# VectorE's order in odd steps: the splits of hT and xc ahead of adding h, and the masks without GpSimd's shift

## The chip, the cores and the metric

One core of a Trainium2 chip runs the whole program. The metric is the device time in microseconds of one execution, the median over the runs shown. The five engines that matter are TensorE (PE, with its weight loads PEld), VectorE (DVE), ScalarE (ACT), GpSimd (POOL) and SyncE (SP, which issues nearly all DMAs). Each has its own instruction order, written out by hand, and they meet only at semaphores.

## The reference, cut to what matters

The input is x, 32 graphs of 256 nodes and 128 features, and adj, 32 matrices of 256 x 256. Two layers, each on a layer norm and with a residual:

```python
# layer 0
h = max(layernorm(x), 0)
d = adj.sum(axis=1) ** -0.5
x = x + (d * adj * d) @ (h @ weight) + bias
# layer 1
h = max(layernorm(x), 0)
c = relu(bn1(conv1x1(h)));  c = bn2(conv17(c))
x_conv = relu(c + h)                         # "xc" in the kernel
s = h @ w_se.T + b_se                        # 3 features
A = exp(-|s_n - s_m|^2) * adj;  msg = relu(h @ w_msg.T + b_msg)
x_nmp = A @ msg                              # "nmp" in the kernel
r, z = sigmoid(gates of x_conv, x_nmp and h)
n = tanh(gi_n + r * gh_n)
x = x + (1 - z) * n + z * h
```

The kernel makes A as `edges`: the exponential (`kern`, by ScalarE) times the copied adjacency tiles (`adjT`), by VectorE's masks.

## The kernel before, in words

The graphs are handled in 16 pairs; a pair's 4 node tiles give operands of 128 x 512. To keep float32 accuracy a product is made of three matmuls on split operands: high part times high part, high times low, low times high (`product`, lines 330 to 332). ScalarE rounds the high part (`hT_hi`, `xc_hi`, `nmp_hi`), and VectorE subtracts it from the exact value to give the low part: `split_h` (line 933, writes hT_lo), `split_xc` (line 1020, writes xc_lo), `split_nmp` (line 1025, writes nmp_lo).

The work is a software pipeline over steps h. In step h an engine works on pair h (convolution front, distances, messages), pair h + 1 (layer 0's aggregation and the second layer norm), pair h + 2 (loads and first layer norm), pair n = h - 2 (gates) and pair h - 3 (output). `sweep` writes steps 2 and 3 out, runs 4 to 11 in a loop of four, and writes 12 to 16 out. The 17-tap convolution is shared between the pairs of an even and an odd step, so steps differ: in odd steps TensorE runs `own_conv` (line 402) and VectorE then adds h into it (`add_h`, line 1036, twice, on banks 0 and 1 of PSUM). In even steps TensorE runs `shared_conv` (line 430), which waits halfway for `own_added`, the semaphore that add_h raises. `join` (line 1062) puts own and shared parts together into `cr`, whose relu is xc.

TensorE's order in a step: `first_conv`, message inputs (line 377), the aggregation of pair h + 1 (line 343), convolution pieces with transposes, projection (line 353) and distances between them, `transpose_h` (line 359), then for pair n the products into ps_ghn, ps_r and ps_gin, `messages` (line 465), then the products into ps_z, which share a PSUM bank with the transposed h and wait for hT_lo_ready of pair h + 1, and at last the nine matmuls with xc. The product into ps_gin waits for half_ghn_ready (ScalarE, line 848), since it reuses that bank.

```python
if exists(h + 1):
    pe.wait_ge(hT_lo_ready, h + 2)
product(ps_z, weight(WHH + z), hp, True, False)
```

VectorE's order in a step is that of its `step` function, shown below: output of pair h - 3, distance operands (lines 950 to 966), residual and statistics of pair h + 1 (`combine_rows`), statistics of pair h + 2's input, the masks (`mask`, line 1016, twice: kern times adjT), `combine_x`, join, add_h in odd steps, and the three splits. The statistics of combine_rows go to GpSimd, `root_x1`: rstd1 (line 1268, a power) and shift1 (line 1270). GpSimd then runs `bias_x` (xb, line 1263), in odd steps `split_sums` (sums_lo, line 1305), and `root_x` (roots, scale and shift of pair h + 2; lines 1253 to 1259). ScalarE normalises with shift1 (`norm_x1`, line 732), copies the adjacency tiles (line 659), relus transposed h into hT_hi, makes half_ghn (line 848), relus into hT (line 851), makes xc_hi (line 695), h0 (line 665) and nmp_hi (line 740). In odd steps of the kernel before, VectorE waits for shift1_ready of pair h + 1 ahead of the masks.

Of the kernel before, what the change touches and what calls it, by code (L numbers as in the profile page):

```python
# [51 lines left out]
def build_program(nc, x, adj, small_in, front_in, taps_in, gates_in, y):  # L52
# [31 lines left out]
    with ExitStack() as ctx:  # L84
# [3 lines left out]
        def sem(name):  # L88
            return ctx.enter_context(nc.semaphore(name))
# [141 lines left out]
        cr_ready, xc_lo_ready, nmp_lo_ready = sem("cr_ready"), sem("xc_lo_ready"), sem("nmp_lo_ready")  # L231
# [3 lines left out]
        rstd1_ready, shift1_ready, hT_lo_ready, c1_lo_ready = sem("rstd1_ready"), sem("shift1_ready"), sem("hT_lo_ready"), sem("c1_lo_ready")  # L235
# [25 lines left out]
        def exists(n):  # L261

            return not isinstance(n, int) or 0 <= n < PAIRS

        def is_first(n):
            return isinstance(n, int) and n == 0
# [623 lines left out]
        def _(dve):  # L890
# [55 lines left out]
            def distance_operands(n):  # L946

                k = 7 * n
                dve.wait_ge(msg_done, n + 1)
                dve.tensor_tensor(feats[:].rearrange("p (b t) f -> p b t f", b=2), ps_ms_tiles[:, :, :, P:MS],  # L950
                                  bse.unsqueeze(1).unsqueeze(1).broadcast_to([P, 2, 2, FEATS]),
                                  ALU.add).then_inc(k_node_ready, 1)
                dve.wait_ge(k_node_ready, k + 1)
                dve.tensor_copy(left_right_hi, feats[:].unsqueeze(2).unsqueeze(2)
                                .broadcast_to([P, TILES, 2, 2, FEATS])).then_inc(k_node_ready, 1)
                dve.tensor_tensor(feats_sq[:], feats[:], feats[:], ALU.mult).then_inc(k_node_ready, 1)
                dve.wait_ge(k_node_ready, k + 3)
                dve.tensor_tensor(left_right_lo, feats[:].unsqueeze(2).broadcast_to([P, TILES, 2, FEATS]),
                                  k_node[:, :, 0:FEATS].bitcast(F32).unsqueeze(2).broadcast_to([P, TILES, 2, FEATS]),
                                  ALU.subtract).then_inc(k_node_ready, 1)  # L960
                dve.tensor_reduce(norm_sq[:], feats_sq[:], mybir.AxisListType.X, ALU.add).then_inc(k_node_ready, 1)
                dve.wait_ge(k_node_ready, k + 5)
                both = norm_sq[:].unsqueeze(2).broadcast_to([P, TILES, 2])
                dve.tensor_scalar(left_right_sq_hi, both, -0.5, None, ALU.mult).then_inc(k_node_ready, 1)
                dve.wait_ge(k_node_ready, k + 6)
                dve.scalar_tensor_tensor(out=left_right_sq_lo, in0=both, scalar=-0.5,  # L966
                                         in1=left_right_sq_hi.bitcast(F32),
                                         op0=ALU.mult, op1=ALU.subtract).then_inc(k_node_ready, 1)
# [21 lines left out]
            def h_share(n, d):  # L990

                dve.wait_ge(tanh_z_ready, n + 1)
                dve.scalar_tensor_tensor(out=h_part[:], in0=tanh_z[:], scalar=1.0, in1=hT[:, d],
                                         op0=ALU.add, op1=ALU.mult).then_inc(h_part_ready, 1)

            def mix(n):

                dve.wait_ge(n_ready, n + 1)
                dve.scalar_tensor_tensor(out=n_part[:], in0=tanh_z[:], scalar=1.0, in1=n_gate[:],
                                         op0=ALU.subtract, op1=ALU.mult).then_inc(n_part_ready, 1)  # L1000
                dve.wait_ge(n_part_ready, n + 1)
                dve.wait_ge(h_part_ready, n + 1)
                dve.tensor_tensor(yT[:], h_part[:], n_part[:], ALU.subtract).then_inc(yT_ready, 1)

            def finish(n, q, d):

                dve.wait_ge(yT_done, n + 1)
                dve.wait_ge(y_stored[q], loads_of(n, q))
                dve.scalar_tensor_tensor(out=OUT[q][:], in0=ps_yT.rearrange("p (t d) -> p t d", t=TILES), scalar=0.5,
                                         in1=RES[d][:], op0=ALU.mult, op1=ALU.add).then_inc(out_ready, 1)  # L1010
# [7 lines left out]
            def split_xc(n):  # L1018
                dve.wait_ge(xc_hi_ready, n + 1)
                dve.scalar_tensor_tensor(out=xc_lo[:], in0=cr, scalar=0.0, in1=xc_hi[:].bitcast(F32),  # L1020
                                         op0=ALU.max, op1=ALU.subtract).then_inc(xc_lo_ready, 1)

            def split_nmp(n, q):
                dve.wait_ge(nmp_hi_ready, n + 1)
                dve.tensor_tensor(nmp_lo[q][:], ps_nmp, nmp_hi[q][:].bitcast(F32), ALU.subtract).then_inc(nmp_lo_ready, 1)  # L1025
# [7 lines left out]
            def add_h(h, d, p):  # L1033

                dve.wait_ge(own_done, h + p)
                dve.scalar_tensor_tensor(out=own[:, p], in0=ps_own[p].rearrange("p (r c) -> p r c", r=2), scalar=bn_scale[:, 1:2],  # L1036
                                         in1=hT[:, d - 1:d + 1].rearrange("p q (c r f) -> p f r (q c)", r=2, f=2)[:, p],
                                         op0=ALU.mult, op1=ALU.add).then_inc(own_added, 1)
# [27 lines left out]
            def measure_rows(n, d):  # L1066
                dve.wait_ge(x1_ready, n + 1)
                measure(RES[d][:], stats1, stats1_ready)

            def combine_rows(n):  # L1070
                combine(n, stats1, parts1, mean1, -1, power1[:], stats1_ready)
# [86 lines left out]
            def step(h, d):  # L1158
                q = d % 2
                n = h - 2  # L1160
                if is_first(n):
                    split_nmp(1, 1)
                if exists(h - 3):
                    h_share(h - 3, (d + 1) % 4)
                    mix(h - 3)
                if exists(h):
                    distance_operands(h)
                if exists(h - 3):
                    finish(h - 3, 1 - q, (d + 1) % 4)
                if exists(h):  # L1170
                    message_bias(h)
                if exists(h + 1):
                    if exists(h - 3):
                        dve.wait_ge(out_ready, h - 2)
                    residual0(h + 1, 1 - q, (d + 1) % 4)
                    measure_rows(h + 1, (d + 1) % 4)
                    combine_rows(h + 1)
                if q == 0 and exists(n):
                    add_own_t(h)
                if q == 1 and exists(h + 2):  # L1180
                    measure_x(h + 2, q)
                if q == 0 and exists(h + 2):
                    measure_x(h + 2, q)
                if q == 1 and exists(h + 1):
                    dve.wait_ge(shift1_ready, h + 2)
                if exists(h):
                    mask(h, d)
                if exists(h + 2):
                    combine_x(h + 2)
                if q == 1 and exists(n):  # L1190
                    join(h - 1, n, 1)
                if q == 1 and exists(h):
                    if exists(n):
                        dve.wait_ge(cr_ready, n + 1)
                    add_h(h, d, 0)
                    add_h(h, d, 1)
                if q == 0 and exists(n):
                    add_shared(h)
                    join(h, n, 0)
                if exists(h + 1):  # L1200
                    split_h(h + 1, (d + 1) % 4)
                if exists(n):
                    split_xc(n)
                if exists(h):
                    split_nmp(h, q)
                if exists(n) and not exists(h):
                    dve.wait_ge(xc_lo_ready, LAST)
                    join(PAIRS, LAST, 1)
                if exists(n):
                    dve.wait_ge(half_ghn_ready, n + 1)  # L1210
                    dve.wait_ge(tanh_r_ready, n + 1)
                    dve.scalar_tensor_tensor(out=rg[:], in0=tanh_r[:], scalar=1.0, in1=half_ghn[:],
                                             op0=ALU.add, op1=ALU.mult).then_inc(rg_ready, 1)
                    dve.wait_ge(rg_ready, n + 1)
                    dve.wait_ge(gin_done, n + 1)
                    dve.tensor_tensor(n_in[:], ps_gin, rg[:], ALU.add).then_inc(n_in_ready, 1)
# [202 lines left out]
```

## Time and profile before

| | |
|---|---|
| median of 3 runs | 386.84 us (384.94 to 387.23) |
| the profiled execution | 386.16 us |
| its span | 384.4 us |
| mean granted TensorE clock | 0.987 |
| PE busy | 363.0 us (94%) |
| PEld busy | 328.2 us (85%) |
| DVE busy | 295.5 us (77%) |
| ACT busy | 258.1 us (67%) |
| POOL busy | 170.6 us (44%) |

Busy is the time in which an engine has an instruction under way. The clock is a share of the full clock. Times in the timelines are microseconds from the span's start.

### The profile page before, as it was taken

Reading aid. Unit: us, or ns where it says so; the run is one execution under the profiler, and the core shown is the slowest. Engines: PE = TensorE matmul, PEld = TensorE weight load, DVE = VectorE, ACT = ScalarE, POOL = GpSimd, SP = SyncE. Lnnn points to the kernel's source line nnn. Section 1 sums busy time; section 2 is a strip of 40 time slices with the busy share of each in tenths; the row PEclk is TensorE's granted clock in tenths of the full one; section 3 lists DMA queues with packets and bytes.
Section 4 is the critical chain, followed back from the end, with each engine's and each line's share of the span. In section 5 each row is a group of like instructions: output and inputs, shape, how many; then the busy total and the mean of one; then the engine's idle time right before and its main releaser. Section 6 shows DMA issues by size and latency. Waiting matters only on the chain.

```text
span 384.4 us, 6984 instructions
## 1 busy us (share of the span) xinstructions
PE 363.0 (94%) x2301; PEld 328.2 (85%) x2301; DVE 295.5 (77%) x782; ACT 258.1 (67%) x578; POOL 170.6 (44%) x190
## 2 busy tenths in 40 slices
PE   5858999999999999999999999999999999999997
PEld 5647889897998979898898979898898979888986
DVE  5697888589795879589795879589795879466675
ACT  4678986768596766858597766867687666562342
POOL 3774877346251826337161825437162734131000
PEclk9878999999999999999999999999999999999999
DMA  7612002030030303011030303021030000000001
GB/s 284 199 58 84 0 3 84 0 107 5 13 99 0 111 0 113 1 68 43 0 109 0 109 0 109 0 61 48 2 110 0 29 3 28 2 28 2 27 2 55
DMA packets 9963, 19.16 MB, mean 50 GB/s; under 512 B 1104, under 2 KB 1616, under 8 KB 9808
## 3 DMA queue, kind: packets, MB, share of 16 engines
q1 hardware_dynamic: 9648, 18.36, 14.2%
q10 hardware_dynamic: 288, 0.47, 0.4%
q8 instruction: 14, 0.23, 0.3%
q14 instruction: 13, 0.11, 0.1%
HBM read 14.62 MB, written 4.19 MB: 49 GB/s over the span
## 4 chain that ended last, share of the span: by engine, by line
PE 66%; DVE 18%; issue 5%; ACT 4%; POOL 3%; DMA 2%; SPq 0%; DVEq 0%; ACTq 0%; POOLq 0%
PE psum L430 16%; PE psum L330 8%; PE psum L331 8%; PE psum L332 8%; PE psum L343 7%; PE psum L465 5%; PE psum L377 4%; DVE stretch_b L1036 3%; PE psum L402 3%; DVE kern L1016 3%; POOL rstd L1268 2%; PE psum L353 2%; DVE RES L926 2%; DMA X<-in_x 2%; DVE stats L894 2%
## 5 line engine op out<-in xcount | busy, mean ns | idle before, releaser
L1297 POOL TENSOR_TENSOR c_lo<-c,c_hi 128x512 fp32r<-128x512 f32 x16 | 26.1, 1634 | 98.3 <-DVE k_node L966 98.3
L1253 POOL TENSOR_TENSOR roots<-powers,minus_half 128x8 f32<-128x8 f32 x16 | 30.5, 1907 | 28.1 <-ACT adjT L659 13.7
L1016 DVE TENSOR_TENSOR kern<-kern,adjT 128x512 f32<-128x512 f32 x32 | 37.1, 1200 | 7.3 <-POOL shift L1270 4.2
L1025 DVE TENSOR_TENSOR nmp_lo<-psum,nmp_hi 128x512 fp32r<-128x512 f32 x16 | 11.1, 691 | 38.6 <-ACT nmp_hi L740 38.5
L1305 POOL TENSOR_TENSOR sums_lo<-sums,sums_hi 128x650 fp32r<-128x650 f32 x16 | 26.3, 1645 | 26.0 <-ACT sums_hi L690 26.0
L343 PE MATMUL psum<-adjT,h 128*128 128x256 f32 x128 | 33.6, 409 | 3.7 <-ACT h L665 3.7
L330 PE MATMUL psum<-hT_hi,w_hi 128*128 128x512 f32 (+1 forms) x65 | 28.9, 445 | 4.5 <-DVE hT_lo L933 4.5
L665 ACT ACTIVATE h<-X,shift,scale 128x128 f32<-128x128 f32 x64 | 26.6, 482 | 7.9 <-POOL shift L1259 7.9
L716 ACT ACTIVATE kL<-psum 32x256 fp32r<-32x256 f32 x32 | 12.0, 375 | 29.0 <-PE psum L445 28.6
L343 PEld LDWEIGHTS psum<-adjT,h 128*128 128x128 f32 x128 | 25.2, 208 | 7.2 <-ACT adjT L659 3.9
L465 PE MATMUL psum<-kern,msg 128*128 128x256 f32 x128 | 30.3, 379 | 0.0
L430 PE MATMUL psum<-sums_hi,w_lo 128*128 128x256 f32 x168 | 29.8, 288 | 0.0
L430 PE MATMUL psum<-sums_lo,w_hi 128*128 128x256 f32 x168 | 28.6, 288 | 0.0
L430 PE MATMUL psum<-sums_hi,w_hi 128*128 128x256 f32 x168 | 28.2, 292 | 0.3 <-issue 0.3
L659 ACT ACTIVATE adjT<-ADJ 128x256 f32<-128x256 f32 x64 | 25.8, 407 | 4.1 <-DMA ADJ<-in_adj 2.1
L465 PEld LDWEIGHTS psum<-kern,msg 128*128 128x128 f32 x128 | 24.1, 189 | 3.8
L402 PE MATMUL psum<-c_hi,w_hi 128*128 128x256 f32 x160 | 25.6, 300 | 0.7 <-ACT c_hi L703 0.7
L331 PE MATMUL psum<-hT_hi,w_lo 128*128 128x512 f32 (+1 forms) x65 | 25.5, 393 | 0.0
L332 PE MATMUL psum<-hT_lo,w_hi 128*128 128x512 f32 (+1 forms) x65 | 25.5, 393 | 0.0
L1268 POOL TENSOR_TENSOR rstd<-power,minus_half 128x4 f32<-128x4 f32 x16 | 18.3, 1142 | 15.3 <-DVE power L909 15.3
L430 PEld LDWEIGHTS psum<-sums_hi,w_hi 128*128 128x128 f32 x168 | 23.5, 189 | 1.1 <-issue 0.7
L740 ACT ACTIVATE nmp_hi<-psum 128x512 fp32r<-128x512 f32 x16 | 9.6, 598 | 21.6 <-PE psum L332 21.1
(161 smaller groups left out, 1072.4 us busy)
## 6 DMA issues: line engine op xcount, KB each, us to landing
ADJ<-in_adj SPq DMA_DIRECT2D x32, 256.0 KB, 3.3
X<-in_x SPq DMA_DIRECT2D x15, 256.0 KB, 3.6
out_y<-stretch_a SPq DMA_DIRECT2D x15, 256.0 KB, 2.1
stretch_a<-in_taps SPq DMA_DIRECT2D x1, 1088.0 KB, 7.5
gates_f<-in_gates SPq DMA_DIRECT2D x1, 576.0 KB, 5.0
X<-in_x ACTq DMA_DIRECT2D x1, 256.0 KB, 2.8
out_y<-stretch_a SPq DMA_DIRECT2D x2, 128.0 KB, 1.8
small<-in_small ACTq DMA_DIRECT2D x1, 200.5 KB, 4.2
```

The lines of the kernel that those rows point to most:

```text
L330: pe.matmul(out, lh, rh, start=first, stop=False)
L331: pe.matmul(out, ll, rh, start=False, stop=False)
L332: return pe.matmul(out, lh, rl, start=False, stop=last)
L343: last = pe.matmul(out[:, b * N:(b + 1) * N], h0[:, b * NT + mt, :], adjT[d][:, b, mt, :], start=mt == 0, stop=mt == NT - 1)
L402: last = pe.matmul(ps_own[p][:, z * N:(z + 1) * N].rearrange("p (g j) -> p g j", g=4), w(w_lo if part == 1 else w_hi, OWN + ((z * 2 + p) * ...
L430: last = pe.matmul(out.rearrange("p (g j) -> p g j", g=4), w(w_lo if part == 1 else w_hi, at + t * P), sums_parts[part == 2][:, signal, :, ...
L465: last = pe.matmul(ps_nmp[:, b * N:(b + 1) * N], msg[:, b * NT + mt, :], edges[:, b, mt, :], start=mt == 0, stop=mt == NT - 1)
L665: last = act.activation(h0[:, t, :], X[q][:, t, :], ACT.Relu, scale=scale0[:, t:t + 1], bias=shift0[:, t:t + 1])
L1016: dve.tensor_tensor(edges[:, b], kern[:, b], adjT[d][:, b], ALU.mult).then_inc(edges_ready, 1)
L1253: pool.tensor_tensor(roots0[q][:], powers0[:], minus_half[:], ALU.pow).then_inc(roots0_ready, 1)
L1297: pool.tensor_tensor(c1_lo[:, :, 2 * q:2 * q + 2, 2:2 + QPH], c1[q][:, :, C1PAD:C1PAD + N].rearrange("p b (j f) -> p f b j", f=4), c1_hi[: ...
L1305: pool.tensor_tensor(sums_lo[:, :, 2 * q:2 * q + 2, 1:SROW], sums[:, :, :, 0:SROW - 1], sums_hi[:, :, 2 * q:2 * q + 2, 1:SROW].bitcast(F32 ...
```

## The change

In VectorE's step function the wait of odd steps on shift1_ready ahead of the masks is taken out. The two add_h, with the wait on cr_ready before them, move from ahead of split_h to behind split_xc. The even steps, other engines and all operations stay as they are.

```diff
                 if q == 0 and exists(h + 2):
                     measure_x(h + 2, q)
-                if q == 1 and exists(h + 1):
-                    dve.wait_ge(shift1_ready, h + 2)
                 if exists(h):
                     mask(h, d)
                 if exists(h + 2):
                     combine_x(h + 2)
                 if q == 1 and exists(n):
                     join(h - 1, n, 1)
-                if q == 1 and exists(h):
-                    if exists(n):
-                        dve.wait_ge(cr_ready, n + 1)
-                    add_h(h, d, 0)
-                    add_h(h, d, 1)
                 if q == 0 and exists(n):
                     add_shared(h)
                     join(h, n, 0)
                 if exists(h + 1):
                     split_h(h + 1, (d + 1) % 4)
                 if exists(n):
                     split_xc(n)
+                if q == 1 and exists(h):
+                    if exists(n):
+                        dve.wait_ge(cr_ready, n + 1)
+                    add_h(h, d, 0)
+                    add_h(h, d, 1)
                 if exists(h):
                     split_nmp(h, q)
```

## Rows read from the trace of the kernel before

**Rows 1.** TensorE's waits: line waited for, us in total, times, longest.
```profile
PE psum L330 <- DVE hT_lo L933: 4.5, 6, 0.8
```

**Rows 2.** Busy by stretch, messages to message inputs, even steps: stretch, length, engines, clock.
```profile
158.63:164.55 5.92, 5.92 (x28) 4.91 (x26) 2.35 (x4) 3.82 (x8) 1.47 (x1) 1.00 0.00 0
...
sum 41.46, PE 41.46 PEld 34.34 DVE 16.48 ACT 25.29 POOL 10.30; mean PE 5.92 PEld 4.91 DVE 2.35 ACT 3.61 POOL 1.47
```

**Rows 3.** The same stretch of six odd steps, columns as in rows 2.
```profile
136.15:143.07 6.92, 6.19 (x28) 4.82 (x26) 4.92 (x7) 3.84 (x8) 1.53 (x3) 1.00 0.00 0
...
sum 41.60, PE 37.12 PEld 28.92 DVE 29.64 ACT 23.16 POOL 9.24; mean PE 6.19 PEld 4.82 DVE 4.94 ACT 3.86 POOL 1.54
```

**Rows 4.** Timeline of TensorE, h = 5, then h = 6: start us, us, instruction.
```profile
135.46 0.39 PE L330 MATMUL psum<-nmp_hi,w_hi 128*128 128x512 f32 x1
...
136.15 1.89 PE L465 MATMUL psum<-kern,msg 128*128 128x256 f32 x8
138.77 0.50 PE L330 MATMUL psum<-hT_hi,w_hi 128*128 128x512 f32 x1 [0.73 <-DVE hT_lo L933]
...
140.27 0.40 PE L330 MATMUL psum<-xc_hi,w_hi 128*128 128x512 f32 x1
...
143.96 1.89 PE L343 MATMUL psum<-adjT,h 128*128 128x256 f32 x8
...
160.16 0.58 PE L330 MATMUL psum<-hT_hi,w_hi 128*128 128x512 f32 x1
```

**Rows 5.** Timeline of VectorE, h = 5 and the start of h = 6.
```profile
130.65 3.53 DVE L1016 TENSOR_TENSOR kern<-kern,adjT 128x512 f32<-128x512 f32 x2 [0.73 <-POOL shift L1270]
...
134.80 1.08 DVE L1062 TENSOR_TENSOR stretch_b<-stretch_b 128x512 f32<-128x512 f32 x1
135.92 2.19 DVE L1036 SCALAR_TENSOR_TENSOR stretch_b<-psum,bn_scale,hT 128x512 f32<-128x512 f32 x2
138.03 0.69 DVE L933 SCALAR_TENSOR_TENSOR hT_lo<-psum,hT_hi 128x512 fp32r<-128x512 f32 x1
138.63 0.68 DVE L1020 SCALAR_TENSOR_TENSOR xc_lo<-stretch_b,xc_hi 128x512 fp32r<-128x512 f32 x1
141.16 0.69 DVE L1025 TENSOR_TENSOR nmp_lo<-psum,nmp_hi 128x512 fp32r<-128x512 f32 x1 [1.85 <-ACT nmp_hi L740]
...
142.69 0.69 DVE L1216 TENSOR_TENSOR stretch_a<-psum,stretch_a 128x512 f32<-128x512 f32 x1
```

**Rows 6.** Timeline of ScalarE, h = 5.
```profile
130.21 0.75 ACT L690 ACTIVATE sums_hi<-sums 128x650 fp32r<-128x650 f32 x1
...
134.47 0.68 ACT L848 ACTIVATE stretch_a<-psum,gate_bias 128x512 f32<-128x512 f32 x1
135.04 0.59 ACT L851 ACTIVATE hT<-psum 128x512 f32<-128x512 f32 x1
...
137.87 1.65 ACT L665 ACTIVATE h<-X,shift,scale 128x128 f32<-128x128 f32 x4 [1.31 <-POOL shift L1259]
140.53 0.60 ACT L740 ACTIVATE nmp_hi<-psum 128x512 fp32r<-128x512 f32 x1 [1.02 <-PE psum L332]
```

**Rows 7.** The chain of waits, at the second mask of h = 5: start us, us, what.
```profile
132.23 1.95 DVE kern L1016
```

**Rows 8.** Timeline of GpSimd, h = 5, and roots of h = 6.
```profile
129.22 1.02 POOL L1268 TENSOR_TENSOR rstd<-power,minus_half 128x4 f32<-128x4 f32 x1 [0.85 <-DVE power L909]
130.32 0.20 POOL L1270 TENSOR_TENSOR shift<-mean,rstd 128x4 f32<-128x4 f32 x1
130.47 1.29 POOL L1263 TENSOR_TENSOR xb<-X,small 128x512 f32<-128x512 f32 x1
131.72 1.92 POOL L1305 TENSOR_TENSOR sums_lo<-sums,sums_hi 128x650 fp32r<-128x650 f32 x1
135.05 2.23 POOL L1253 TENSOR_TENSOR roots<-powers,minus_half 128x8 f32<-128x8 f32 x1 [1.41 <-DVE powers L909]
...
156.13 1.65 POOL L1253 TENSOR_TENSOR roots<-powers,minus_half 128x8 f32<-128x8 f32 x1 [2.31 <-ACT adjT L659]
```

**Rows 9.** Timeline of VectorE, the join of h = 6.
```profile
156.43 1.08 DVE L1062 TENSOR_TENSOR stretch_b<-stretch_b 128x512 f32<-128x512 f32 x1
```

## The prediction

> **What bounds the kernel now.** I read the waits of TensorE first, then the busy time by stretch, then the timelines of the four engines over one odd step (h = 5), with an even step (h = 6) as the control. After the start-up one wait of TensorE keeps coming back: a product (line 330) waits for VectorE's hT_lo (line 933), six times [rows 1]. Every other matmul stretch of an even step is solid: between the start of the messages (line 465) and the next step's message inputs (line 377) TensorE is busy for 5.92 us of 5.92 at a granted clock of 1.00, and seven such stretches sum to 41.46 us, 5.92 each [rows 2]. The same work in the odd steps takes 6.91 to 6.98 us, with six stretches summing to 41.60 us [rows 3]. The loss is therefore 41.60 - 6 x 5.92 = 6.08 us, 1.01 us for each of h = 3, 5, 7, 9, 11 and 13. I trust this more than the listed idle time (4.5 us), because it compares starts with starts, while the ends of matmuls are modelled. So TensorE is the bound, and what it loses in odd steps is this one wait.
>
> In h = 5 the messages start at 136.15. In the even step the product behind them starts 1.53 us later, so here it would want hT_lo at 137.68; it starts at 138.77 [rows 2, 4]. VectorE runs the join (134.80), both add_h (135.92, 2.19 us for the pair), and only then split_h, 138.03 to 138.72 [rows 5]. What split_h reads was there long before: ScalarE's relu into hT ended at 135.04 + 0.59 = 135.63 [rows 6].
>
> **The change, part by part.**
>
> *split_h ahead of add_h.* The join ends at 134.80 + 1.08 = 135.88, after hT at 135.63. split_h then runs about 135.9 to 136.6, against a need at 137.68, so 1.1 us is to spare and the stall goes. Gain: 1.01 us in each of six steps, 6.08 us together. Nothing depends here on the join becoming earlier.
>
> *split_xc ahead of add_h.* ScalarE's xc_hi starts behind the join and hT, near 135.9, and split_xc needs its result; with 0.6 to 0.7 us for each it runs about 136.6 to 137.3. TensorE's first product with xc stands at 140.27 before, and at 139.26 with the stall gone [rows 4]. No gain and no cost.
>
> *add_h moves back by two instructions.* It has no new wait: the wait on cr_ready goes with it, and split_xc has by then waited for more. The pair lasts 2.19 us and runs about 137.3 to 139.5. Behind it on VectorE's queue stands split_nmp, which waited for ScalarE's nmp_hi until 141.16 and will want to start a microsecond earlier, at 140.15 [rows 5]. That idle stretch hides the pair with 0.6 us left; without it each microsecond past 140.15 would go into tanh(r)'s consumer and n_in. Those who wait for add_h itself are the shared convolution halfway through the next step, many microseconds away. In h = 15 there is no split_h, and TensorE doesn't stall in its stretch either, so I put it at nothing.
>
> *The mask no longer waits for shift1.* VectorE sat idle 0.73 us before its first mask [rows 5], so the masks can start at 129.92. I cost this edit at nothing as a gain: split_h already has its slack, and messages start 2 us after the masks end (130.65 + 3.53 = 134.18 against 136.15). What it may cost is the interesting part. The masks and GpSimd's work hinder each other: the pair of masks lasts 3.53 us, and the second alone is on record for 1.95 us from 132.23 [rows 5, 7]. GpSimd's xb runs 130.47 to 131.76 and sums_lo 131.72 to 133.64 [rows 8]. The second mask ends 0.54 us after sums_lo does, so a mask by itself takes about 0.55 us and the rest was waiting for GpSimd. The other way round, GpSimd's roots take 2.23 us where VectorE is in its join as they start, and 1.65 us in the even step, 0.58 us less [rows 5, 8, 9]. Now the first mask would start at 129.92, in the middle of GpSimd's rstd (129.22 to 130.24), and shift1 (130.32, 0.20 us) would meet it or the second mask.
>
> The Trainium skill, "SBUF — State Buffer", section "Who interferes with whom", speaks against this edit: a VectorE instruction with two SBUF inputs and a GpSimd instruction that reads SBUF exclude each other, and whichever issues first blocks the other until it finishes. The odd step's rows agree with that. The even step's do not wholly: roots started at 156.13, the join followed at 156.43 and still took its usual 1.08 us [rows 8, 9].
>
> From the rows, then: the first mask runs 129.92 to about 130.5, since a GpSimd power that has already begun didn't delay the join. Shift1 is late by 0.0 to 0.3 us, and gets its turn between the masks as sums_lo did. ScalarE is in its split of sums until 130.21 + 0.75 = 130.96 anyway [rows 6], and began the normalisation at 130.85, so it loses at most 0.1 us. Behind that, in ScalarE's order, stands half_ghn, done at 134.47 + 0.68 = 135.15, and the product that waits for it starts at 135.46 [rows 4, 6]: 0.3 us of slack. Cost: nothing. Its bounds: 0 from below (a gain is excluded, as TensorE waits for neither mask nor shift), from above the two rivals below. If the mask were kept off by rstd until 130.24, as the skill's rule would have it, shift1 would end near 131.0 and ScalarE would lose 0.15 us, still inside the slack, and the sum would stay.
>
> **Sum.** The profiled execution took 386.16 us, 0.68 below the median of 386.84 and 1.22 above the fastest run, 384.94. 386.16 - 6.08 = 380.08; with a third of the median's 0.68 added, since the profiled execution lies between the runs, I forecast 380.3 us.
>
> **Rivals.**
>
> *A, as summed*, 380.3, chance 0.70.
>
> *B, shift1 waits for both masks.* For it: the masks follow each other closely, and rstd's write may come late too. Then shift1 ends at 129.92 + 2 x 0.55 + 0.2 = 131.2, the normalisation starts 0.45 us late, half_ghn is done at 135.60, and TensorE waits some 0.2 us for it, six times: 380.08 + 1.2 = 381.3. Against it: sums_lo got in between two masks. Chance 0.12.
>
> *C, GpSimd's later work slides.* The masks push xb, sums_lo and roots back by up to 1 us. ScalarE's h0 (line 665), which waited for shift0 until 137.87, would end at 140.5 instead of 139.5, where nmp_hi wants to start at 140.53 - 1.01 = 139.52 [rows 6]. n_in would end at 142.69 + 0.69 - 1.01 + 0.99 = 143.36, and the aggregation that needs its bank is due at 143.96 - 1.01 = 142.95 [rows 4, 5]: 0.45 us, six times, 382.8. For it: the slack of h0 vanishes exactly with the stall. Against: GpSimd's total work is the same and the masks are done sooner. Chance 0.08; a further 0.06 that some such wait eats more and the time stays within 1%.
>
> *D, slower.* If GpSimd isn't let in until VectorE has gone through masks, the six small operations of combine_x (0.7 us) and the join, shift1 ends at 129.92 + 1.1 + 0.7 + 1.08 + 0.2 = 133.0. The normalisation is 2.2 us late, half_ghn ends at 137.35, and TensorE waits 1.9 us instead of 1.01: six times 0.9 more, 391.6. It decides from the point where shift1 ends after 132.1 (the 0.3 of slack and the 1.01 used up). Against it stands the same wedged sums_lo. Chance 0.04.
>
> **Range and chances.** Within 1% (3.9 us) is what a measurement of this kernel can't tell from no change; faster means below 383.0. A, B and half of the spread of C lie there: 0.87. Same 0.09, slower 0.04. The range goes from 378.8 (the fastest run less 6.08) to 383.0 (C's time and a little), which leaves out D and the worst of C.
>
> **What would show it.** No wait of line 330 for line 933 in odd steps, and 5.92 us from messages to message inputs in all of them. Split_h near 136, add_h directly ahead of an idle stretch before split_nmp. For B: the idle time of ScalarE before the normalisation (line 732), and a wait of line 330 for half_ghn (line 848). C: a wait of line 343, or h0 directly against nmp_hi on ScalarE. The prediction falls if TensorE's stretch stays near 6.9 us with another releaser named, or if the own convolution's end, ahead of the transposes, moves late.

## The result, and the profile after

The changed kernel takes 380.64 us (median of 6 runs, 380.36 to 381.23) against 386.92 us (6 runs, 384.94 to 387.42) for the kernel before: a ratio of 0.985, 95% interval 0.982 to 0.987. That is 6.3 us less. The forecast was 380.3 us, in a range of 378.8 to 383.0. The profiled execution took 380.37 us, with a span of 378.6.

The list of TensorE's waits in the changed kernel (line waited for, us in total, times, longest) begins with those of the start-up. Line 330, which headed it before [rows 1], isn't in it any more:

```profile
PE psum L343 <- ACT h L665: 3.6, 1, 3.6
PE psum L359 <- ACT xn L732: 3.4, 2, 2.9
...
PE psum L402 <- ACT c_hi L703: 0.7, 1, 0.7
```

The busy time by stretch, from messages to message inputs in the six odd steps (stretch, length, then PE, PEld, DVE, ACT, POOL busy, granted clock, DMA), answers to rows 3:

```profile
135.42:141.33 5.91, 5.91 (x27) 4.90 (x26) 4.65 (x7) 3.44 (x7) 0.98 (x3) 1.00 0.00 0
...
sum 35.46, PE 35.46 PEld 29.39 DVE 27.89 ACT 20.62 POOL 5.87; mean PE 5.91 PEld 4.90 DVE 4.65 ACT 3.44 POOL 0.98
```

The six stretches went from 41.60 to 35.46 us, 6.14 us less. That is the whole difference of the two executions behind the start-up: from the first of these stretches to the end of the span it is 384.4 - 92.52 = 291.88 us before and 378.6 - 92.86 = 285.74 us after, again 6.14. In the stretch itself TensorE is now busy without a gap. The start-up happened to take 0.34 us longer in the profiled execution of the changed kernel, which is why the spans differ by 5.8 only.

VectorE's timeline in h = 5 (start us, us, instruction), which answers to rows 5. Step h = 5 stands 0.73 us earlier here:

```profile
129.14 1.30 DVE L1016 TENSOR_TENSOR kern<-kern,adjT 128x512 f32<-128x512 f32 x2
130.36 1.26 DVE L900 TENSOR_TENSOR parts<-stats 128x8 f32<-128x8 f32 x1
131.53 0.16 DVE L901 TENSOR_TENSOR parts<-stats 128x4 f32<-128x4 f32 x1
131.72 1.34 DVE L903 TENSOR_SCALAR mean<-parts 128x4 f32<-128x4 f32 x1
...
133.33 1.10 DVE L1062 TENSOR_TENSOR stretch_b<-stretch_b 128x512 f32<-128x512 f32 x1
134.93 0.69 DVE L933 SCALAR_TENSOR_TENSOR hT_lo<-psum,hT_hi 128x512 fp32r<-128x512 f32 x1 [0.50 <-ACT hT L851]
135.54 0.68 DVE L1020 SCALAR_TENSOR_TENSOR xc_lo<-stretch_b,xc_hi 128x512 fp32r<-128x512 f32 x1
136.13 2.18 DVE L1036 SCALAR_TENSOR_TENSOR stretch_b<-psum,bn_scale,hT 128x512 f32<-128x512 f32 x2
139.42 0.69 DVE L1025 TENSOR_TENSOR nmp_lo<-psum,nmp_hi 128x512 fp32r<-128x512 f32 x1 [1.11 <-ACT nmp_hi L740]
```

GpSimd's in the same step, which answers to rows 8 (lines behind the edit are numbered two lower):

```profile
128.49 1.02 POOL L1266 TENSOR_TENSOR rstd<-power,minus_half 128x4 f32<-128x4 f32 x1 [0.86 <-DVE power L909]
129.59 0.31 POOL L1268 TENSOR_TENSOR shift<-mean,rstd 128x4 f32<-128x4 f32 x1
129.85 1.74 POOL L1261 TENSOR_TENSOR xb<-X,small 128x512 f32<-128x512 f32 x1
131.55 1.48 POOL L1303 TENSOR_TENSOR sums_lo<-sums,sums_hi 128x650 fp32r<-128x650 f32 x1
133.57 2.23 POOL L1251 TENSOR_TENSOR roots<-powers,minus_half 128x8 f32<-128x8 f32 x1 [0.54 <-DVE powers L909]
```

Three things are to be seen. hT_lo is ready at 135.62, where the product that waits for it starts at 136.96. add_h lies in front of 1.11 us of idle time. And the two masks take 1.30 us, not 3.53, but most of what they save comes back right behind them. Two small operations that otherwise take 0.17 us take 1.26 and 1.34 us, the one until xb ends (131.59), the other until sums_lo ends (133.03). The first mask started at 129.14, in the middle of GpSimd's rstd (128.49 to 129.51), and wasn't held up: the pair took 0.65 us each.

### The profile page after: what moved, and what is told of

Same layout as the page of the kernel before. It is cut to its first block, busy times and chain, and to the rows that moved or that the text cites. A ratio compares the mean times of both kernels' runs of the same rounds, so it can differ in the third digit from the quotient of the medians.

```text
span 378.6 us, 6982 instructions
## 1 busy us (share of the span) xinstructions
PE 361.4 (95%) x2301; PEld 328.7 (87%) x2301; DVE 295.2 (78%) x782; ACT 257.4 (68%) x578; POOL 172.6 (46%) x190
## 3 DMA queue, kind: packets, MB, share of 16 engines
HBM read 14.62 MB, written 4.19 MB: 50 GB/s over the span
## 4 chain that ended last, share of the span: by engine, by line
PE 87%; ACT 4%; DVE 3%; DMA 2%; POOL 2%; issue 1%; SPq 0%; ACTq 0%; POOLq 0%; DVEq 0%
PE psum L430 16%; PE psum L402 14%; PE psum L331 10%; PE psum L332 10%; PE psum L330 10%; PE psum L465 7%; PE psum L343 7%; PE psum L377 4%; PE psum L353 3%; DMA X<-in_x 2%; PE psum L359 2%; PE psum L365 2%; PE psum L455 2%; ACT xn L732 1%; PE psum L445 1%
## 5 line engine op out<-in xcount | busy, mean ns | idle before, releaser
L1303 POOL TENSOR_TENSOR sums_lo<-sums,sums_hi 128x650 fp32r<-128x650 f32 x16 | 23.7, 1482 | 26.0 <-ACT sums_hi L690 26.0
L1016 DVE TENSOR_TENSOR kern<-kern,adjT 128x512 f32<-128x512 f32 x32 | 23.4, 772 | 3.2 <-ACT kern L726 3.2
L430 PEld LDWEIGHTS psum<-sums_hi,w_lo 128*128 128x128 f32 x168 | 24.0, 189 | 0.0
```

The costliest lines, as they stand in the source:

```text
L430: last = pe.matmul(out.rearrange("p (g j) -> p g j", g=4), w(w_lo if part == 1 else w_hi, at + t * P), sums_parts[part == 2][:, signal, :, ...
L1303: pool.tensor_tensor(sums_lo[:, :, 2 * q:2 * q + 2, 1:SROW], sums[:, :, :, 0:SROW - 1], sums_hi[:, :, 2 * q:2 * q + 2, 1:SROW].bitcast(F32 ...
```

## The experiments

Each expectation was on record before its run. The kernel before took 386.82 us beside the order alone, the masks alone, split_xc left behind and xb out of the way; 386.72 us beside add_h without its cover and the three runs with a late shift1; and 387.16 us beside the last two.

**The order alone.**

```diff
+                if q == 1 and exists(h + 1):
+                    dve.wait_ge(shift1_ready, h + 2)
                 if exists(h):
                     mask(h, d)
```

> The changed kernel with the wait on shift1 ahead of the odd masks put back: only the order of the splits and add_h differs from the kernel before. Theory (the order alone removes the stall, because split_h starts at the end of the join whatever the masks do): all of the gain, 380.3 to 381.0 us, TensorE's stretch from messages to message inputs 5.92 us in odd steps, masks still 3.5 us a pair. Rival (the gain came from the masks starting 0.73 us earlier): the stall stays at 0.7 to 1.0 us in each of six steps, 385 to 387 us.

380.90 us, ratio 0.985 (0.983 to 0.986), as much as the full change. VectorE's timeline in h = 5 of this kernel:

```profile
130.75 3.54 DVE L1016 TENSOR_TENSOR kern<-kern,adjT 128x512 f32<-128x512 f32 x2 [0.73 <-POOL shift L1270]
...
134.91 1.08 DVE L1062 TENSOR_TENSOR stretch_b<-stretch_b 128x512 f32<-128x512 f32 x1
135.84 0.67 DVE L933 SCALAR_TENSOR_TENSOR hT_lo<-psum,hT_hi 128x512 fp32r<-128x512 f32 x1
```

The masks are as late and as long as ever, and split_h follows directly on the join. hT_lo is done at 136.51. The messages start at 136.26 here, so the product wants it at 137.8, and the stretch is 5.91 us. The order is enough.

**The masks alone.**

```diff
-                if q == 1 and exists(h + 1):
-                    dve.wait_ge(shift1_ready, h + 2)
```

> The kernel before with only the wait on shift1 taken out; add_h stays ahead of the splits. Theory (VectorE's wait on GpSimd ahead of the masks is 0.73 us of the chain that ends in split_h, so it ends 0.73 us earlier of the 1.01 us that it was late): the stall shrinks to about 0.3 us in each of six steps, 382.0 to 383.0 us. Rival one (as the prediction costed it: nothing by itself, as the time saved by the masks is lost to GpSimd's port): 386.5 to 387.3 us. Rival two (the masks alone would have been enough): below 381.2 us.

381.89 us, ratio 0.988 (0.986 to 0.990): 4.9 us of the 6.3. By stretch, in the odd steps:

```profile
135.16:141.36 6.20, 6.19 (x27) 4.82 (x26) 4.20 (x7) 3.43 (x7) 0.78 (x3) 1.00 0.00 0
...
sum 37.03, PE 37.02 PEld 28.93 DVE 25.06 ACT 20.59 POOL 4.64; mean PE 6.17 PEld 4.82 DVE 4.18 ACT 3.43 POOL 0.77
```

VectorE's timeline in h = 5 of this kernel:

```profile
128.89 1.29 DVE L1016 TENSOR_TENSOR kern<-kern,adjT 128x512 f32<-128x512 f32 x2
...
133.08 1.10 DVE L1062 TENSOR_TENSOR stretch_b<-stretch_b 128x512 f32<-128x512 f32 x1
134.21 2.20 DVE L1036 SCALAR_TENSOR_TENSOR stretch_b<-psum,bn_scale,hT 128x512 f32<-128x512 f32 x2
136.30 0.71 DVE L933 SCALAR_TENSOR_TENSOR hT_lo<-psum,hT_hi 128x512 fp32r<-128x512 f32 x1
```

The stretches keep (37.03 - 35.46) / 6 = 0.26 us of stall each, where the kernel before had 1.02. The 0.73 us that VectorE no longer waits for shift1 reach split_h whole: it starts 1.14 us after the messages instead of 1.88. They don't come as shorter masks, since the time lost to GpSimd comes a little later in the chain, but it is no more than it was: from the first mask to the join it is 4.19 us here and 4.15 us before. The two edits overlap. Each alone brings 4.9 or 5.9 us, together 6.3.

**split_xc left behind add_h.**

```diff
-                if exists(n):
-                    split_xc(n)
                 if q == 1 and exists(h):
                     ...
                     add_h(h, d, 0)
                     add_h(h, d, 1)
+                if exists(n):
+                    split_xc(n)
```

> The changed kernel with split_xc put back behind add_h: the order is split_h, add_h, add_h, split_xc. Theory (xc_lo is due at 138.5 in the trace of the changed kernel's step h = 5, and add_h moved ahead makes it ready about 135.6 + 2.2 + 0.7 = 138.4, so it is just in time or up to 0.2 us late): 380.5 to 382.0 us. Rival (the move of split_xc matters as much as that of split_h): over 383 us.

380.07 us (379.04 to 380.78), ratio 0.984 (0.982 to 0.985). It isn't slower than the full change. In the profiled execution, the fastest of the four, nearly all of the difference lies in the start-up: the messages of h = 3 begin at 91.51, 1.35 us earlier than in the changed kernel's, while the six stretches sum to 35.49 us against 35.46. xc_lo came at 136.96 and just made it, as these weight loads, ahead of the matmul with xc at 137.19, show:

```profile
136.72 0.19 PEld L332 LDWEIGHTS psum<-nmp_lo,w_hi 128*128 128x128 f32 x1
137.08 0.19 PEld L330 LDWEIGHTS psum<-xc_hi,w_hi 128*128 128x128 f32 x1 [0.17 <-issue]
```

The load comes 0.36 us after the one before it instead of 0.23, and the matmul isn't late. So only split_h had to move, but with split_xc behind add_h nothing is left to spare.

**add_h without its cover.**

```diff
                 if exists(h):
                     split_nmp(h, q)
+                if q == 1 and exists(h):
+                    if exists(n):
+                        dve.wait_ge(cr_ready, n + 1)
+                    add_h(h, d, 0)
+                    add_h(h, d, 1)
```

with the same lines taken out ahead of split_nmp.

> The changed kernel with add_h (and its wait) moved one place further back, behind split_nmp, so that the idle stretch ahead of split_nmp doesn't hide it. Theory (add_h is free only because of that idle stretch; behind it the 2.19 us delay rg and n_in, for which TensorE's aggregation has about 0.5 us of slack): 1.6 to 1.8 us lost in each of six or seven odd steps, 390.5 to 393.5 us, slower than the kernel before. Rival (add_h costs nothing wherever it stands behind split_h): 380.3 to 381.5 us.

392.05 us, ratio 1.015 (1.010 to 1.019): slower than the kernel before. TensorE's waits begin with a new line, the aggregation waiting for n_in:

```profile
PE psum L343 <- DVE stretch_a L1214: 7.9, 6, 1.4
PE psum L343 <- ACT h L665: 3.7, 1, 3.7
...
PE psum L365 <- DVE stretch_a L1003: 1.3, 1, 1.3
```

One place further back the pair of add_h costs 11.4 us more than the full change by the medians. Start against start, the stretch from the message inputs of an odd step to the distances of the next step takes 9.26 to 9.47 us in six steps, against 7.82 in the changed kernel: 1.6 us each, 9.4 us together. A seventh loss of 1.6 us stands behind the messages of h = 15, where a transpose (line 365) waits: from there to the end of the span it is 33.64 us against 32.08. So an odd step loses 1.6 us, seven times. That is what the idle stretch ahead of split_nmp is worth.

**xb out of the way.**

```diff
-                if exists(h + 2):
+                if q == 0 and exists(h + 2):
                     bias_x(h + 2, q)
                 ...
                     root_x(h + 2, q)
+                if q == 1 and exists(h + 2):
+                    bias_x(h + 2, q)
```

> The changed kernel with GpSimd's xb moved behind its roots, scale and shift in odd steps. Theory (VectorE instructions with two SBUF inputs and GpSimd instructions that read SBUF exclude each other for the whole instruction): GpSimd goes from shift1 straight to sums_lo, so one of the two VectorE operations that took 1.26 and 1.34 us in combine_x falls back to 0.17 us, and combine_x ends about 1.2 us earlier; the join then ends before roots starts, and roots takes 1.65 us, not 2.23. The time stays at 380.3 to 381.0 us, since TensorE waits for none of it. Rival (the long small operations are slow for another reason, such as a shared rate): both stay over 0.8 us, or both shrink a little.

380.48 us, ratio 0.984 (0.982 to 0.986), the same as the full change. VectorE in h = 5 of this kernel, then GpSimd:

```profile
130.04 1.46 DVE L900 TENSOR_TENSOR parts<-stats 128x8 f32<-128x8 f32 x1
131.43 0.15 DVE L901 TENSOR_TENSOR parts<-stats 128x4 f32<-128x4 f32 x1
131.61 0.17 DVE L903 TENSOR_SCALAR mean<-parts 128x4 f32<-128x4 f32 x1
...
130.00 1.47 POOL L1303 TENSOR_TENSOR sums_lo<-sums,sums_hi 128x650 fp32r<-128x650 f32 x1 [0.42 <-ACT sums_hi L690]
133.13 1.64 POOL L1251 TENSOR_TENSOR roots<-powers,minus_half 128x8 f32<-128x8 f32 x1 [1.65 <-ACT adjT L659]
```

One of the two long operations is gone and the other ends with sums_lo (131.47), and roots takes 1.64 us. The join starts 1.0 us earlier in the step, not the 1.2 us that I expected. One operation back at 0.17 us, and a roots that starts as the join ends and takes its short time, both point to exclusion, not to a shared rate. TensorE gains nothing, since by now it waits for none of this.

**shift1 made late.** In odd steps GpSimd computes extra powers, whose result isn't used, ahead of rstd1.

```diff
                 pool.wait_ge(stats1_ready, 10 * (n + 1))
+                if extra:
+                    for k in range(1):
+                        pool.tensor_tensor(scratch[:, k, 0:1], power1[:, 0:1], minus_half[:, 0, 0:1], ALU.pow)
```

One element:

> As the run with a power of 4 elements, but of 1 element: shift1 comes 0.4 to 0.6 us later. Theory (0.5 to 0.55 us of slack in all): nothing or next to nothing lost, 380.3 to 381.3 us. Rival (the slack is smaller than the prediction said, so that its case B was near): 381.5 to 383 us.

Four elements:

> The changed kernel with one extra power of 4 elements on GpSimd ahead of rstd1 in odd steps (its result isn't used): shift1 comes about 1.05 us later. Theory (slack of 0.25 us in ScalarE's order ahead of the normalisation, and 0.26 to 0.3 us between half_ghn and the product that waits for it): TensorE loses about 0.5 us in each of six odd steps, 383.2 to 384.2 us, with a wait of line 330 for half_ghn or of line 359 for the normalisation. Rival (the chain through shift1 has no bearing, or much more slack): 380.3 to 381.2 us.

Two times four:

> As the run with a power of 4 elements, but two of them: shift1 comes about 2.1 us later. Theory (each further microsecond behind the slack is lost whole): about 1.55 us lost in each of six odd steps, 389 to 391 us, slower than the kernel before; this is the point from which the prediction's case D decides (1.0 us beyond the slack is where the gain is gone). Rival (some of it is hidden by other work): under 387 us.

382.19, 385.13 and 391.98 us (ratios to the kernel before 0.988, 0.995 and 1.014; intervals 0.985 to 0.992, 0.994 to 0.997 and 1.010 to 1.019). All three are slower than I expected, each by 0.9 or 1.0 us above the upper end of its range. One row by stretch for each, from the distances (line 455 of the kernel before) to the message inputs in h = 5: first the changed kernel, then one, four and two times four elements.

```profile
128.07:141.33 13.26, 13.26 (x78) 11.71 (x77) 11.39 (x23) 10.34 (x26) 7.29 (x7) 1.00 0.12 41
```
```profile
129.26:142.78 13.52, 13.52 (x78) 11.63 (x77) 11.35 (x23) 10.45 (x26) 7.29 (x8) 1.00 0.11 42
```
```profile
128.70:142.74 14.04, 13.65 (x79) 11.64 (x78) 10.25 (x23) 10.46 (x26) 8.46 (x8) 1.00 0.13 42
```
```profile
130.38:145.50 15.12, 13.63 (x79) 11.63 (x78) 9.11 (x23) 10.46 (x26) 8.21 (x9) 1.00 0.13 43
```

The ends of shift1, in the same order of the three:

```profile
131.30 0.39 POOL L1272 TENSOR_TENSOR shift<-mean,rstd 128x4 f32<-128x4 f32 x1
```
```profile
131.40 0.22 POOL L1272 TENSOR_TENSOR shift<-mean,rstd 128x4 f32<-128x4 f32 x1
```
```profile
134.06 0.34 POOL L1272 TENSOR_TENSOR shift<-mean,rstd 128x4 f32<-128x4 f32 x1
```

The stretch grows by 0.26, 0.78 and 1.86 us. Measured from the start of the distances, shift1 ends 1.83 us after it in the changed kernel and 2.43, 2.92 and 4.02 in the three, so it is 0.60, 1.09 and 2.19 us late. The cost is the lateness less 0.33 us in all three, within 0.02. The normalisation itself starts 2.05 us after the distances in the changed kernel and 2.46, 2.96 and 4.06 in the three, so it is 0.41, 0.91 and 2.01 us late: 0.13 to 0.15 us more than each costs. Of the 0.33 us of slack, 0.19 lie in ScalarE's order and 0.14 behind the normalisation, where I had put 0.3.

Why, ScalarE and the weight loads of TensorE show. With one extra element, in h = 5:

```profile
131.72 1.65 ACT L733 ACTIVATE xn<-RES,shift,rstd 128x128 f32<-128x128 f32 x4 [0.29 <-POOL shift L1272]
...
136.07 0.19 PEld L331 LDWEIGHTS psum<-nmp_hi,w_hi 128*128 128x128 f32 x1 [0.33 <-ACT stretch_a L849]
```

In the changed kernel the same weight load starts at 134.49, with its matmul at 134.73, and half_ghn was done at 134.42:

```profile
134.49 0.19 PEld L330 LDWEIGHTS psum<-nmp_hi,w_hi 128*128 128x128 f32 x1
```

The wait stands ahead of the weight load, which runs 0.24 us ahead of the matmul. Measured to the load, half_ghn had 0.07 us of slack, and a load may be about 0.1 us late before its matmul is (the run with split_xc behind add_h). Together that is near the 0.14 us found.

The run with two times four elements also shows, in h = 5, VectorE beside GpSimd's powers, the two extra ones and rstd:

```profile
131.45 1.29 DVE L1017 TENSOR_TENSOR kern<-kern,adjT 128x512 f32<-128x512 f32 x2
...
133.39 1.08 DVE L1063 TENSOR_TENSOR stretch_b<-stretch_b 128x512 f32<-128x512 f32 x1
```
```profile
130.80 2.21 POOL L1269 TENSOR_TENSOR scratch<-power,minus_half 128x4 f32<-128x4 f32 x2 [0.85 <-DVE power L910]
132.98 1.00 POOL L1270 TENSOR_TENSOR rstd<-power,minus_half 128x4 f32<-128x4 f32 x1
```

The masks run wholly under the extra powers and the join starts under rstd, and both take their usual time. VectorE isn't held up here by a power that has begun.

**half_ghn made earlier.** The same two delays, with ScalarE's half_ghn ahead of the relu into hT_hi in odd steps.

```diff
+                if q == 1 and exists(n):
+                    act.wait_ge(ghn_done, n + 1)
+                    act.activation(half_ghn[:], ps_ghn, ACT.Identity, bias=gate_bias[:, 2:3],
+                                   scale=0.5).then_inc(half_ghn_ready, 1)
                 if exists(h + 1):
                     act.wait_ge(hT_done, h + 2)
                     act.activation(hT_hi[:, (d + 1) % 4], ps_hT, ACT.Relu).then_inc(hT_hi_ready, 1)
-                if exists(n):
+                if q == 0 and exists(n):
                     act.wait_ge(ghn_done, n + 1)
                     ...
```

One element:

> The run with one extra power of 1 element (382.19 us, 0.26 us lost in each of six odd steps), with ScalarE making half_ghn one place earlier in odd steps, ahead of the relu into hT_hi. Theory (the late shift1 costs TensorE time through half_ghn alone, because the weight load of the product into ps_gin carries the wait and starts about 0.24 us ahead of its matmul; 0.48 us earlier half_ghn is in time again): 380.3 to 381.2 us. Rival (the time is lost elsewhere, in the transposes or in GpSimd's later work): still 381.8 us or more.

Four elements:

> The run with one extra power of 4 elements (385.13 us, 0.75 us lost in each of six odd steps), with the same earlier half_ghn. Theory (two waits share the loss there: the transposes wait 0.40 us for the normalisation, line 359 of the kernel before, and half_ghn takes the rest): only the wait of the transposes is left, 0.4 to 0.5 us in each of six steps, 382.8 to 383.8 us. Rival (half_ghn has no part in it): 384.7 to 385.5 us.

381.57 us, ratio 0.986 (0.984 to 0.989), and 384.48 us, ratio 0.994 (0.991 to 0.997): both miss what I expected. The stretches tell more than the times, whose intervals overlap with those of the runs without the swap:

```profile
129.23:142.63 13.40, 13.40 (x79) 11.72 (x77) 11.38 (x23) 10.50 (x26) 7.30 (x8) 1.00 0.11 41
```
```profile
127.45:141.34 13.89, 13.48 (x78) 11.71 (x77) 10.26 (x23) 10.49 (x26) 7.92 (x8) 1.00 0.13 42
```

In both, the wait of the weight load for half_ghn is gone, and the stretch is 0.12 and 0.15 us shorter than without the swap (13.52, 14.04). What is left, 0.14 and 0.63 us, lies in the transposes, which come up to or behind the late normalisation. With four elements they are listed with 0.41 us of idle time:

```profile
132.13 0.66 PE L360 MATMUL psum<-ident,xn 128*128 128x128 f32 x4 [0.41 <-ACT xn L733]
```

With one element no idle time is listed at all, and still 0.14 us are gone: the transposes take 0.66 us there instead of 0.60, and what follows starts later. So my theory that half_ghn alone carries the loss fell. It carries 0.12 to 0.15 us in either case, and the transposes the rest. The normalisation is 0.41 and 0.92 us late in these two runs, for a cost of 0.14 and 0.63 us: with half_ghn out of the way the slack behind the normalisation is 0.27 to 0.29 us, twice the 0.14 us found with it in its old place.

## Why the prediction was right, and where it wasn't

- **The size of the stall**, 6.08 us, from starts against starts: the stretches gave back 6.14. The listed idle time (4.5 us) would have been a quarter too small. Measured by medians, the gain is 6.3 us. The level that it was taken off, the profiled execution plus a third of the way to the median, was a guess: off the median of 386.84 it gives 380.8 us, and the result, 380.64, lies between that and the forecast.
- **split_h ahead of add_h removes all of it by itself**: shown by the order alone, 380.90 us. It was forecast at 135.9 to 136.6 with 1.1 us to spare; the order alone has it at 135.84 to 136.51, with 1.3 us to spare.
- **split_xc moves for nothing**: shown, 380.07 us with it left behind.
- **add_h is hidden by the idle time ahead of split_nmp**: shown, and its price without that cover is 11.4 us, 1.6 us in each of seven odd steps. The prediction put 0.6 us behind the pair; with the earlier join it is 1.11, and 0.79 us with the order alone.
- **The masks without their wait cost and bring nothing**: right beside the new order (380.64 against 380.90 us, within the spread of the runs). For the edit by itself it would have been wrong, as it is worth 4.9 us there. The prediction didn't say so, since it only costed the second edit behind the first.
- **What meets shift1**: forecast 0.0 to 0.3 us late. It took 0.31 us instead of 0.20, so about 0.1 us late, and ScalarE didn't wait. As in case A, the first mask wasn't kept off by rstd, and shift1 ended at 129.90, as the first mask gave way to the second. The size of a mask was wrong: 0.55 us was worked out from the overlap with sums_lo, and the pair takes 1.30 us, 0.65 each. That changes nothing in the sum and would make B and D dearer. I had not foreseen that combine_x's small operations would be the ones to wait for xb and sums_lo.
- **The term that was mis-sized** is the slack behind the normalisation: "the product that waits for it starts at 135.46 [rows 4, 6]: 0.3 us of slack". The delayed runs show 0.14 us, because the wait stands ahead of the weight load and not of the matmul. It didn't touch the sum, because shift1 was only 0.1 us late and ScalarE's own order took that up. But it makes case B dearer: 0.45 us of delay for ScalarE would cost 0.31 us in each of six odd steps, 1.9 us and not 1.2. It also brings case D's decision point nearer: the gain is used up when the normalisation is 1.01 + 0.14 = 1.15 us late, not 1.3. The run with two times four elements, 2.01 us late there, was slower than the kernel before: that shows D's price, not its cause, which didn't come. My expectations for the delayed runs carried the same error.
- **Case C** didn't come: xb was 0.45 us longer, but sums_lo no longer had to wait (1.48 us instead of 1.92) and roots started 133.57, 0.75 us earlier in the step than before. Its price was also added up a little high: 143.36 against 142.95 is 0.41 us and not 0.45. Half of C's chance with those of A and B makes 0.86, not 0.87.

Where VectorE met xb and sums_lo, the later operation lasted until the earlier was done. In that the rows of the changed kernel and of the run with xb out of the way agree with the Trainium skill's "SBUF — State Buffer", section "Who interferes with whom", by which whoever issues first holds the ports that the two engines share for the whole instruction. The section also counts tensor_scalar, when its operands meet certain conditions, among the VectorE operations that can take the shared ports; the trace agrees, with line 903 at 1.34 us, until sums_lo ended. For GpSimd's powers the rows differ from the rule, and the measurement decides: masks and joins, with two SBUF inputs, that started under a running power took their usual 1.3 and 1.1 us. The other way round the power does lose time: roots took 2.23 us where it started under the join, and 1.64 us where it started as the join ended. Why a power behaves so isn't shown.

## What to carry to other kernels

On an engine with a written order, look at what stands directly ahead of the operation that the bound engine waits for, and ask which of it has a later reader: moving 2.2 us of such work into an idle stretch took 1.0 us off each of six steps, and one place further on it lost 1.6 us in each of seven. Two edits that shorten the same chain don't add up, so each has to be timed alone before both are kept. Measure slack on TensorE to the weight load that carries the wait rather than to its matmul, and settle it with a delay of known length if much hangs on it.

## What the runs showed of the hardware

In these runs a wait of TensorE cost more than its listed idle time. The stall of 1.01 us was listed with 0.73 [rows 4], and delays that showed no idle time at all, or 0.41 us, took 0.14 and 0.63 us from the stretch. Comparing starts over the same work gave a price that the medians bear out. Work that VectorE and GpSimd couldn't do at the same moment was not saved by starting one of them earlier: the masks became 2.2 us shorter, and 2.3 us of waiting appeared in two operations of 0.17 us behind them. What was saved is the 0.73 us of waiting ahead of the masks, which could start beside GpSimd's power.
